# A gate loop split off from the layer-norm loop it was fused with

## What was changed

The loop over tiles is cut in two. The first loop does the norm and the transposes of all 16 tiles. A barrier of TensorE, VectorE and ScalarE follows, and then a second loop does the gate of all 16 tiles. The gate gets two sets of PSUM banks and two buffers of the weights to transpose, taken in turn; its other small buffers stay single. The operations and their sizes stay as they were.

```diff
+    wbf1 = sb("wbf1", (128, 8), BF16)
+    wbfp = [wbf, wbf1]
...
             rel[("xnev", s, tt + 2)] = em.val("ss")
-            xnev_tt = em.val("ss")
-
-            if phases < 2:
-                continue
-            bank = P[2]
-            em.wait_val("t", "ss", xnev_tt)
+
+        if phases < 2:
+            continue
+        em.barrier()
+        for tt in range(NT):
+            par = tt % 2
+            bank = P[2 + 2 * par]
+            gbank = P[3 + 2 * par]
+            wb = wbfp[par]
             em.wait_val("t", "ss", rel.get(("gate", s, tt), 0))
...
-            rel[("gate", s, tt + 1)] = em.val("ss")
+            rel[("gate", s, tt + 2)] = em.val("ss")
...
-            em.op("v", lambda v: v.tensor_scalar(wbf[:, :], gw1[:, :], gr1[:, :], None,
-                                                 op0=ALU.mult), inc="sv")
+            em.op("v", lambda v, wb=wb: v.tensor_scalar(wb[:, :], gw1[:, :], gr1[:, :], None,
+                                                        op0=ALU.mult), inc="sv")
...
-            em.op("t", lambda t: t.transpose(P[3][:, :].bitcast(BF16)[0:8, 0:128],
-                                             wbf[:, :], idb[:, :]), inc="st")
+            em.op("t", lambda t, gbank=gbank, wb=wb:
+                  t.transpose(gbank[:, :].bitcast(BF16)[0:8, 0:128],
+                              wb[:, :], idb[:, :]), inc="st")
...
-            rel[("wTev", s, tt + 1)] = em.val("ss")
+            rel[("wTev", s, tt + 2)] = em.val("ss")
```

More of the change, by code:

```diff
@@ L351, in build_program @@
                                                         gr1[:, :], None, op0=ALU.mult))
-            em.op("v", lambda v: v.tensor_scalar(wbf[:, :], gw1[:, :], gr1[:, :], None,
-                                                 op0=ALU.mult), inc="sv")
+            em.op("v", lambda v, wb=wb: v.tensor_scalar(wb[:, :], gw1[:, :], gr1[:, :], None,
+                                                        op0=ALU.mult), inc="sv")
             em.wait("t", "sv")
             em.wait_val("t", "ss", rel.get(("wTev", s, tt), 0))
-            em.op("t", lambda t: t.transpose(P[3][:, :].bitcast(BF16)[0:8, 0:128],
-                                             wbf[:, :], idb[:, :]), inc="st")
+            em.op("t", lambda t, gbank=gbank, wb=wb:
+                  t.transpose(gbank[:, :].bitcast(BF16)[0:8, 0:128],
+                              wb[:, :], idb[:, :]), inc="st")
             em.wait("s", "st")
-            em.op("s", lambda sc, tt=tt:
+            em.op("s", lambda sc, tt=tt, gbank=gbank:
                   sc.activation(wT[0:8, tt * 128:(tt + 1) * 128],
-                                P[3][:, :].bitcast(BF16)[0:8, 0:128], AI), inc="ss")
-            rel[("wTev", s, tt + 1)] = em.val("ss")
+                                gbank[:, :].bitcast(BF16)[0:8, 0:128], AI), inc="ss")
+            rel[("wTev", s, tt + 2)] = em.val("ss")
         if phases < 3:
```

## The program it belongs to

```python
xn = _layernorm(x)                               # over the 1024 features
attn = attention(xn)                             # q, k with rope, causal softmax, Wo
g = softmax(xn @ gate_w + gate_b)                # 8 experts per token
w = g * (g >= 0.1)
w = w / where(sum(w) == 0, 1, sum(w))
ffn = sum over e of w[:, e] * (xn @ expert_w[e] + expert_b[e])
out = x + attn + ffn
```

## Where the time went without the edit

| | before |
|---|---|
| time, median of 2 runs | 3565.97 us (3549.55 to 3582.39) |
| profiled execution, its own time | 3553.73 us |
| its span on the slowest core (core 4) | 3552.2 us |
| mean granted TensorE clock, all cores | 0.857 to 0.861 |
| busy: TensorE, ScalarE, VectorE | 72%, 33%, 31% |
| norm and gate, first sequence | about 31 to 257 us |
| norm and gate, second sequence | about 1790 to 2020 us |
| in 31 to 257 us busy: TensorE, VectorE, ScalarE | 27.9, 63.6, 97.7 us of 226 |

### Its profile

The page is one execution under the profiler, slowest core; times in us unless marked ns, Lnnn a source line. Parts: engine busy times, 40 slices in busy tenths (PEclk is TensorE's granted clock), DMA queues, the critical chain, the costliest instruction groups (busy, mean ns, idle before and its releaser), DMA issues.

```text
span 3552.2 us, 34635 instructions; the slowest of 8 cores (3524.6 to 3552.2 us)
## 1 busy us (share of the span) xinstructions
PE 2550.5 (72%) x11560; PEld 998.1 (28%) x11720; DVE 1088.4 (31%) x1902; ACT 1187.4 (33%) x2668; POOL 189.6 (5%) x365
## 2 busy tenths in 40 slices
PE   0119877798775399889921198777987753997999
PEld 0003322243221044334410143222432211442443
DVE  1226600075001244334322275001740012442443
ACT  2431278723786000000034323886238850000000
POOL 1000000000000100100000000000000001001000
PEclk9999977898787599989955598788988865998999
DMA  3112300020000322232211211000100002114221
GB/s 86 36 35 36 43 4 5 5 30 2 4 4 4 72 36 36 84 71 36 54 60 36 48 30 31 4 4 4 31 1 5 4 4 72 36 36 116 38 48 60
DMA packets 41820, 120.23 MB, mean 34 GB/s; under 512 B 8486, under 2 KB 8616, under 8 KB 36784
## 3 DMA queue, kind: packets, MB, share of 16 engines
q0 software_dynamic: 32432, 101.24, 14.5%
q1 hardware_dynamic: 9216, 16.78, 1.3%
HBM read 157.84 MB, written 16.78 MB: 49 GB/s over the span
## 4 chain that ended last, share of the span: by engine, by line
PE 58%; ACT 19%; DVE 11%; issue 6%; DMA 4%; POOL 2%; DVEq 1%; ACTq 0%; POOLq 0%; SPq 0%
PE P L688 28%; PE P L381 12%; ACT s_ptA L560 6%; PE P L548 5%; PE P L574 4%; ACT s_ptB L563 4%; PE P L579 3%; PE P L555 2%; DMA s_ws<-wex 2%; ACT s_xnT L315 1%; ACT L340 1%; ACT L295 1%; ACT s_xn_tok L301 1%; ACT s_onT L593 1%; DVE s_t1b L445 1%
## 5 line engine op out<-in xcount | busy, mean ns | idle before, releaser
L688 PE MATMUL P<-s_ws,s_xnT 128*128 128x512 bf16 x4012 | 888.8, 382 | 115.0 <-DMA s_ws<-wex 110.7
L381 PE MATMUL P<-s_xnT,s_ws 128*128 128x512 bf16 x2496 | 577.1, 383 | 38.0 <-DMA s_ws<-wvn 29.3
L709 DVE SCALAR_TENSOR_TENSOR s_UB<-P,s_wcol,s_UB 128x512 f32<-128x512 f32 x512 | 384.4, 751 | 619.6 <-PE P L688 619.6
L688 PEld LDWEIGHTS P<-s_ws,s_xnT 128*128 128x128 bf16 x4096 | 402.7, 98 | 601.1 <-issue 125.2
L574 PE MATMUL P<-s_ptA,s_UB 128*65 128x512 bf16 (+3 forms) x640 | 272.9, 426 | 258.7 <-ACT s_ptB L563 253.4
L560 ACT ACTIVATE s_ptA<-P,s_negmh 128x512 bf16<-128x512 f32 (+3 forms) x640 | 397.7, 621 | 163.2 <-PE P L555 102.4
L563 ACT ACTIVATE s_ptB<-P,s_negmh 128x512 bf16<-128x512 f32 (+3 forms) x640 | 394.8, 617 | 0.0
L548 PE MATMUL P<-s_UB 64*128 64x512 bf16 (+3 forms) x1280 | 351.5, 426 | 2.0 <-DVE s_negmh L522 2.0
L381 PEld LDWEIGHTS P<-s_xnT,s_ws 128*128 128x128 bf16 x2560 | 242.3, 99 | 331.0 <-issue 59.6
L295 ACT ACT_TABLE_LOAD x32 | 41.1, 1283 | 751.1 <-DVE s_lr L293 751.1
L579 PE MATMUL P<-s_ptB,s_UB 128*65 128x512 bf16 (+3 forms) x640 | 275.3, 430 | 0.0
(11 more groups left out here) (110 smaller groups left out, 1646.0 us busy)
## 6 DMA issues: line engine op xcount, KB each, us to landing
s_ws<-wex POOLq DMA_DIRECT2D x36, 1024.0 KB, 10.2
s_UB<-x POOLq DMA_DIRECT2D x32, 512.0 KB, 4.4
s_UB<-x POOLq DMA_DIRECT2D x64, 256.0 KB, 7.2
out<-s_UB SPq DMA_DIRECT2D x64, 256.0 KB, 2.0
s_ws<-wqp POOLq DMA_DIRECT2D x16, 256.0 KB, 5.2
s_ws<-wqs POOLq DMA_DIRECT2D x16, 256.0 KB, 7.0
s_ws<-wkp POOLq DMA_DIRECT2D x16, 256.0 KB, 8.2
s_ws<-wks POOLq DMA_DIRECT2D x16, 256.0 KB, 9.4
```

The lines of the kernel that those rows point to most:

```text
L381: t.matmul(psum[:, 0:512], sl[:, woff + fc * 128: woff + (fc + 1) * 128], xnT[:, fc * L + win * 512: fc * L + (win + 1) * 512], start=(fc ...
L688: t.matmul(bank[:, 0:512], src[:, fc * L + tt * 128: fc * L + (tt + 1) * 128], wslot[slot][:, fc * 512:(fc + 1) * 512], start=(fc == 0), s ...
L709: v.scalar_tensor_tensor(asl, bank[:, 0:512], wcol[:, tt * 8 + e: tt * 8 + e + 1], asl, op0=ALU.mult, op1=ALU.add), inc="sv")
```

## On the chip

Change in run time: -4.3%.

| | before | after |
|---|---|---|
| median, all executions | 3550.34 us (10 runs) | 3397.88 us (11 runs) |
| profiled execution, its own time | 3553.73 us | 3398.14 us |
| its span, slowest core | 3552.2 us (core 4) | 3396.6 us (core 3) |
| mean granted TensorE clock by core | 0.857 to 0.861 | 0.862 to 0.865 |

The split kernel is faster: ratio 0.9572, 95% interval 0.9537 to 0.9608, or 152.5 us by the medians.

A forecast was written before the change was run, and what follows sets the result against it. The norm-and-gate stage was taken as a serial chain: 9.34 us per tile instead of 14.15 saves 154 us over 32 tiles, 140 to 150 after corrections. Predicted 3418 us, 8 times in 10 between 3392 and 3446.

The forecast's parts named there:

- A stage in which nothing is saturated is one chain per tile: Norm-and-gate stage: each tile is one serial chain through VectorE, ScalarE and TensorE, 14.15 us, wholly on the path.
- The loads stand on the path at 1.28 us each: Fused norm-and-gate loop: ScalarE loads a function table twice per tile with the chain waiting; split, once per loop.
- ScalarE sets the norm step at 4.65 us: Norm loop: statistics run under ScalarE's work, leaving 3.97 us plus 0.20 square root and 0.48 wait per tile.
- The gate stays serial at 4.69 us: Gate loop: transpose sits before the next tile's matmuls on TensorE; 5.97 us less a table load per tile.
- About 5 us per sequence lost at the loops' ends: Correction to the gain: each loop's first tile is not overlapped and the barrier adds a little.
- Loads of x as tight as ScalarE: Norm loop: loads land in 4.4 us; estimated 9.4 us per two tiles, no slower than 4.7 a tile, without slack.
- The counter-case, TensorE's clock: Projections and experts: mean clock 0.86 falling by 0.04 in some 2,500 us of matmuls gives about 3,530 us; given little chance.

## Looking back

### Why the prediction was right

The forecast was 3418 us, and 3397.88 was measured; a gain of 148 us from 3565.97 was forecast, and one of 152.5 us from 3550.34 was measured. The main cause is that the layer norm and the gate no longer alternate tile by tile in one serial chain, and it has two halves that runs told apart. Half is ScalarE's table loads: with the loop left fused but the square root replaced by an exponential (the true deviation is left out), so that 63 of the stage's 64 loads went, the kernel took 3470.96 us, 77.6 us less than the kernel before, timed beside it at 3548.58. The other half is overlap, the next tile's statistics on VectorE beside ScalarE's work: with the loop split but two loads per tile put back it took 3481.02 us, 67.6 us less than before, or an estimated 74 without the 32 added instructions of 0.2 us. Taking the overlap away confirms it: with the loop split, the loads few, and VectorE made to wait with each tile's statistics for the copies of the tile before, it took 3483.64 us, 85.5 us more than the split kernel. That is some 11 us more than the overlap is worth, since in this order the gate's transpose of the weights, 0.20 us and a hand-over to TensorE, stands in the chain, where the fused order ran it beside the next statistics; the split gains nothing by itself.

**A stage in which nothing is saturated is one chain per tile.** This was the premise, and right. The busiest engine of the stage, ScalarE, had been busy for 97.9 of 226 us, and the stage shrank by a third with VectorE's and TensorE's work unchanged.

**The loads stand on the path at 1.28 us each.** Right: with the square root replaced in the fused loop, the two stages of core 1 got shorter by (258.38 - 217.10) + (229.66 - 189.18) = 81.8 us for 63 loads, 1.30 us for a load (1.23 by the times of the whole kernel). With two loads per tile put into the split norm loop the time rose from 3397.88 to 3481.02 us, as 60 more loads and the added instructions make it. The Trainium skill's page "ScalarE: Activation LUTs", section "Table sets: the hidden batching unit", gives the rule to batch activations by table set; the trace agrees, 64 loads became 4. The same page, in "What ACT_TABLE_LOAD costs", has 1283 ns for the load, as the rows have, and some 1380 ns for a drain beside it, 2.66 us in all; the 1.30 us measured here show no such second half.

**ScalarE sets the norm step at 4.65 us.** Right in kind; that 4.62 us were measured is in part luck. The statistics, 2.46 us to the reciprocal, fit under the transposes and copies, and the profile has ScalarE waiting for them 0.5 us in the first sequence. But the sum put the square root behind the copies, and it runs beside the last one, so that ScalarE's own step is 4.53 us; four later steps of 4.73 to 5.19 us, with late statistics, bring the mean back up.

**The gate stays serial at 4.69 us.** Right in kind, a little too long: 4.47 us. The sum was read from the end of the copies to the end of the transpose, with a hand-over of 0.14 us from ScalarE to TensorE in it (95.78 to 95.92 us) and the transpose's full 0.27 us; in the split loop the next matmuls stand behind the transpose on TensorE itself and start 0.20 us after its start. That term, 0.22 us in 32 tiles, is 7 us. The gate's second set of banks and buffers had been given no share in the sum, and rightly: with one set the kernel took 3396.22 us.

**About 5 us per sequence lost at the loops' ends.** Right: on core 3 the mean step had been (220.34 - 37.33) / 13 = 14.08 us between requests for x, so that 16 x (14.08 - 4.62 - 4.47) = 79.8 us would come without ends, and 74.1 and 76.5 us came.

**Loads of x as tight as ScalarE.** Right. The estimate, 9.4 us per two tiles, was a little high, as a load landed in 3.8 us instead of 4.4, and two steps of ScalarE take 9.06. There was no slack: the statistics often waited for the load (1.30 us in a usual step), and in the step where they waited 2.04 us, ScalarE waited 0.54 us for them and the step took 5.19 us.

**The counter-case, TensorE's clock.** A granted clock lower by 0.04 in the projections and experts would have paid back most of the gain. It did not come: the granted clock in the two matmul stages was 0.88 and 0.87 before and after, and TensorE was busy 1250.5 and 1252.8 us before, 1251.2 and 1251.3 us after.

**The base.** Most of the 20 us between forecast and time is none of these: the forecast was counted from 3565.97 us, a median of two executions that differed by 33 us, and ten executions have 3550.34 us. From there the same 148 us would have given 3402 us, 4 us from the time measured.

### What to carry to other kernels

Where no engine is busy for half of a stage, follow one tile through the timeline and count the chain, not the busy shares; work taken off an engine counts there only if the chain stands on it. Two short dependent jobs fused in one loop cost twice when they need different activation tables and when the second holds back the start of the first's next round; here either repair alone gave about half of the gain (77.6 us, and some 74). Splitting a loop is worth what then runs side by side: with the overlap withheld the split kernel took 3483.64 us, more than the 3470.96 us of the fused one with 1 load of 64. A second buffer brought nothing here (3396.22 us with one set, 3397.88 with two), as program order on one engine already keeps the two uses apart.

### What the runs showed of the hardware that was not expected

In the norm-and-gate stage the granted clock read 1.00 of 2.4 GHz in the first sequence, where TensorE had done nothing before, and 0.50 (1.2 GHz) in the second, which expert matmuls at 1.00 and 14 us of idle TensorE precede. TensorE's busy time was nevertheless the same, 27.95 and 27.94 us for the same 288 instructions before, 27.22 and 27.24 us after. Whether these short, spaced matmuls do not depend on the clock, or one of the readings does not hold, the rows do not tell. For the gain it did not matter: the stage shrank by 74 us at 1.00 and by 76 us at 0.50.
